# Top-2 experts: adding the experts' rows to the tokens inside the experts' stage

**Trace summary.** The page is one execution under the profiler, slowest core; times in us unless marked ns, Lnnn a source line. Parts: engine busy times, 40 slices in busy tenths (PEclk is TensorE's granted clock), DMA queues, the critical chain, the costliest instruction groups (busy, mean ns, idle before and its releaser), DMA issues. The chain is left out here.

```text
span 2280.6 us, 27515 instructions
## 1 busy us (share of the span) xinstructions
PE 1561.8 (68%) x6887; PEld 1090.1 (48%) x6887; DVE 1618.9 (71%) x4121; ACT 1082.0 (47%) x1608; POOL 923.6 (40%) x773
## 2 busy tenths in 40 slices
PE   3779963858574995557237788857677888867481
PEld 3357751324432774355135556536455665554450
DVE  5327847476621784777976999998559999966688
ACT  2315643553231663225215778846247787743261
POOL 1555760140055576205524354433134544512163
PEclk9979986879687998768679999988889999988595
DMA  7212316000012232100000000000000000000001
GB/s 270 111 63 82 100 56 241 1 0 0 1 38 79 66 99 67 61 1 1 0 37 1 0 0 0 0 0 0 1 1 0 0 0 0 0 0 1 1 0 37
DMA packets 36380, 80.68 MB, mean 35 GB/s; under 512 B 13264, under 2 KB 17360, under 8 KB 35664
## 3 DMA queue, kind: packets, MB, share of 16 engines
q1 hardware_dynamic: 25936, 56.61, 7.0%
q0 software_dynamic: 9216, 19.02, 2.6%
q10 hardware_dynamic: 1152, 4.19, 0.5%
HBM read 39.64 MB, written 40.14 MB: 35 GB/s over the span
## 5 line engine op out<-in xcount | busy, mean ns | idle before, releaser
L2553 PE MATMUL ea_p_s<-e_ikt,ea_iqs 128*128 128x512 f32 x1024 | 283.4, 419 | 53.8 <-ACT ea_relu L2628 46.6
L2628 ACT ACTIVATE ea_relu<-ea_p_s 128x1024 f32<-128x1024 f32 x256 | 251.2, 1027 | 92.6 <-PE ea_p_s L2553 85.4
L2499 POOL TENSOR_TENSOR ea_relu<-ea_relu,e_tiebreak 128x1024 f32<-128x1024 f32 x64 | 150.7, 2375 | 252.5 <-ACT ea_relu L2634 252.5
L2553 PEld LDWEIGHTS ea_p_s<-e_ikt,ea_iqs 128*128 128x128 f32 x1024 | 183.6, 191 | 137.5 <-ACT ea_relu L2628 79.7
L2714 DVE MAX8 ea_cand<-ea_score 128x8 f32<-128x64 f32 x1024 | 180.9, 264 | 7.7 <-DVE ea_score L2707 7.7
L2506 POOL TENSOR_TENSOR ea_relu<-ea_relu 128x1024 f32<-128x1024 f32 x64 | 150.4, 2372 | 0.6 <-ACT ea_relu L2634 0.6
L2559 PE MATMUL ea_p_l<-e_kt,ea_qs 128*128 128x512 f32 x256 | 123.2, 605 | 39.8 <-DVE g_x L2777 39.8
L2634 ACT ACTIVATE ea_relu<-ea_relu,ea_first_weights 128x1024 f32<-128x1024 f32 x128 | 140.0, 1149 | 0.2 <-POOL ea_first_weights L2489 0.2
L2573 PE MATMUL ea_p_l<-ea_probt,e_v 128*128 128x128 f32 x1024 | 126.8, 284 | 7.4 <-ACT ea_probt L2645 7.4
L2567 PE MATMUL ea_p_l<-g_ident,ea_prob 128*128 128x128 f32 x512 | 74.2, 307 | 83.3 <-ACT ea_prob L2638 83.3
L2573 PEld LDWEIGHTS ea_p_l<-ea_probt,e_v 128*128 128x128 f32 x1024 | 121.3, 198 | 18.2 <-ACT ea_probt L2645 17.9
(11 more groups left out here) (712 smaller groups left out, 4357.0 us busy)
## 6 DMA issues: line engine op xcount, KB each, us to landing
x_slots<-early_zeros SPq DMA_DIRECT2D x16, 650.0 KB, 7.0
y_rows<-early_zeros SPq DMA_DIRECT2D x16, 512.0 KB, 7.9
ae_rows<-x_slots SPq DMA_DIRECT2D x8, 650.0 KB, 5.5
ce_rows<-x_slots SPq DMA_DIRECT2D x8, 650.0 KB, 5.3
ae_weights<-w_top SPq DMA_DIRECT2D x16, 256.0 KB, 2.9
ce_weights<-w_top SPq DMA_DIRECT2D x16, 256.0 KB, 2.8
af_w1t<-w1t_top SPq DMA_DIRECT2D x1, 2048.0 KB, 8.7
af_w<-w_top SPq DMA_DIRECT2D x1, 2048.0 KB, 13.7
```

Source lines behind the costliest of these rows:

```text
L2499: nc.gpsimd.tensor_tensor(part, part, tiebreak[:, half * HALF:(half + 1) * HALF], ALU.add).then_inc(pooled.sem, 1)
L2553: last = nc.tensor.matmul(p_s[:, k % 2, c * GROUP:(c + 1) * GROUP], iqs[:, h, :], ikt[:, part, at:at + GROUP], start=(part == 0), stop=(pa ...
L2628: nc.scalar.activation(relu[:, k, :], p_s[:, k % 2, :], ACT.Relu).then_inc(rectified.sem, 1)
```

**Timings so far.**

- time, median of three runs: 2282.61 us (2280.46 to 2282.95)
- profiled execution: 2282.45 us, span 2280.6 us, mean granted TensorE clock 0.862
- busy: PE, DVE, ACT, POOL: 68%, 71%, 47%, 40%
- sends `y_rows<-ae_outs` and `y_rows<-ce_outs` on GpSimd: 80 each, 85.6 and 85.5 us, 1.07 us each
- additions `g_x<-g_x,ac_got` and `g_x<-g_x,cc_got` on VectorE: 8 each, 348.8 to 362.2 us and 913.8 to 927.3 us

**Reference program.**

```
x = x + 0.5 * _L0_ffn_ref(_layernorm(x), ...)     # mixture "a"
x = x + _L0_attn_ref(_layernorm(x), ...)          # "b"
x = x + 0.5 * _L0_ffn_ref(_layernorm(x), ...)     # mixture "c"
x = x + 0.5 * _L1_ffn_ref(_layernorm(x), ...)     # "d"
...
# _L0_ffn_ref, for each expert e:
    x_e = x_flat[idx]                             # up to cap rows of its tokens
    y_e = _ffn(x_e, W1[e], b1[e], W2[e], b2[e])   # gelu(x @ w1 + b1) @ w2 + b2
    w = jnp.where(valid, w_tok[idx], 0.0)
    y_flat = y_flat.at[idx].add(y_e * w[:, None])
    y_flat = jnp.where(overflow[:, None], y_fb, y_flat)
```

**Patch.** The combination's loads, additions and statistics become the tail of the experts' stage, in the same block. SyncE and ScalarE wait until all sends of the stage have landed and then load the planes over the first 64 of the 80 tiles of `outs`; `got` is a view of it. In the last turn TensorE does the back-transposes of the last unit but one before the down products of the last unit.

```diff
-        experts_top2(nc, tag + "e", g, 1 if io else 2)
-        combine_top2(nc, tag + "c", g, x)
+        experts_top2(nc, tag + "e", g, x, 1 if io else 2)
...
+        PART = 8
+        got = outs[:, 0:2 * TILES, :].rearrange("p (k t) d -> p k t d", k=2)
+        loaded = [s.sem(f"loaded{q}") for q in range(TILES // PART)]
+        vdone = s.sem("vdone")
         sent = s.gather_sem("sent")
...
+        planes = g.y_rows[PLANES:YROWS, :].rearrange("(k p t) d -> k p t d", k=2, p=P)
+
+        def load_plane(eng, k):
+            eng.wait_ge(sent, 16 * E * ROWS0)
+            for q in range(TILES // PART):
+                part = slice(q * PART, (q + 1) * PART)
+                eng.dma_start(got[:, k, part, :], planes[k][:, part, :]).then_inc(loaded[q], 16)
...
+            load_plane(sp, 0)        # end of SyncE's part
...
             in_turns(pe, two_experts)
+            out(TURNS - 1, U - 2)
             down(TURNS - 1, U - 1)
-            out(TURNS - 1, U - 2)
             out(TURNS - 1, U - 1)
...
             copy_y(TURNS - 1, U - 1)
+            load_plane(act, 1)
...
             weigh_rows(TURNS - 1, U - 1)
+            link = Chain(dve, vdone)
+            for q in range(TILES // PART):
+                part = slice(q * PART, (q + 1) * PART)
+                dve.wait_ge(loaded[q], 32)
+                for k in range(2):
+                    link(nc.vector.tensor_tensor(x[:, part, :], x[:, part, :], got[:, k, part, :], ALU.add))
+                for t in range(q * PART, (q + 1) * PART):
+                    nc.vector.bn_stats(g.stats[:, t, :], x[:, t, :])
```

More of the change, by code:

```diff
@@ L711, in _, with experts_top2 @@
                 link(nc.vector.scalar_tensor_tensor(share, wt[:, k, :], 0.5, valid[:, :], ALU.mult, ALU.mult))
-def experts_top2(nc, tag, g, clears):
+def experts_top2(nc, tag, g, x, clears):
     w = g.w0
@@ L909, in later_constants @@
     return Beside(fuse_sync, fuse_tensor, hawk_vector, fuse_vector, hawk_scalar)
[L912 to L945, removed]
 HID = 192
```

**Predicted.** It took the kernel to be bound, where changed, by GpSimd's last send, stage close, plane read-back and VectorE's additions; about 4.5 us saved in each of two mixtures, 9 us of 2282.6 us, gave 2274 us, between 2267 and 2281 us.

**Outcome.** The edit saved 0.56% of the run time.

The changed kernel takes 2267.69 us in the median (2266.88 to 2270.4), against 2280.46 us (2277.7 to 2282.95) for the kernel before, run beside it. The ratio is 0.9944, with a 95% interval of 0.9930 to 0.9959: 12.8 us faster, or 9 to 16 us by the interval. The forecast was 2274 us, between 2267 and 2281.

A forecast was written before the change was run, and what follows sets the result against it.

The forecast's parts named there:

- The path: Second mixture, last send to first plane load: an 8.3 us hole in no engine's busy time; VectorE adds only after the read-back.
- the confirmation of the writes and the wake-up: Between last send and first plane load: estimated at 2 to 3 us of the 8.3 us hole, which stay.
- the longer close: Behind the combination, where close and clearing move: up to 1 us added; a close with five semaphores took 0.3 us there.
- the rest of the hole: After the data is out, 0.9 us past issue: 7.4 us of write confirmation, stage close, semaphore clearing and next stage's opening.
- The strongest other side: Confirmation fills nearly the whole hole, saving nothing; clearing twenty more semaphores adds about 1.2 us twice, giving 2285 us.
- The reordering: Last turn: worth nothing, as GpSimd, at 1.26 us a send, reaches rows weighed at 890.47 us only at 898.32 us.

**Why the prediction was right in its mechanism and short in its size.**

- **The main cause.** The kernel became 12.8 us faster (2280.46 to 2267.69 us) because GpSimd's drain at the close of the experts' stage no longer stands between the landing of the last scattered row and the loads that read the rows back. Behind a run of indirect sends that drain took 6.6 us, once in each of two mixtures: the trace of the kernel before records it from 901.98 to 908.56 us, between the last landing at 901.80 us and the first load at 908.80 us. That it is the cause was shown by putting it back: the merged kernel, with its loads released by GpSimd, took 2269.3 us, and 2282.0 us with one drain of GpSimd ahead of the release. The wait from the last send's issue to the first load then rose from 1.34 to 7.91 us. In the changed kernel the drain still runs, from 895.34 to 901.92 us, but beside the loads, issued from 895.18 us on, and the additions behind them.

- **The path** was named rightly: a hole of 8.3 us with no engine busy and the DMA engines idle in ten slices of 0.8 us, which the merged stage can close. It is 1.29 us now, and the 5 us from the loads' issue to the first addition and VectorE's 16.3 us behind it stayed, as said.

- **The step that failed is a size.** Of the 8.3 us the prediction let 2 to 3 us stay, as an estimate for the confirmation of the writes and the wake-up, for which it had no row, and took off up to 1 us for the longer close. By these terms 4.3 to 6.3 us are saved in each mixture; the 4.5 us that it went by is near the lower end, where the middle would have been 5.3 us. The stay measured 1.29 us, the longer close 0.0 us in the first mixture and 0.3 us in the second, so about 7 us and not 4.5 us were saved each time. That is 14 us against the 9 us forecast, with 0.7 us of it given back in three places of 0.1 to 0.3 us. That the 2267.7 us still lay inside the forecast's 2267 to 2281 us, by 0.7 us, is owed to the width of the range. The rows that size the stay were in the trace before, in its DMA view (the last number is the median us from the start of a send's issue to its landing):

```profile
...
y_rows<-ae_outs,ae_name POOLq DMA_INDIRECT x80, 2.4
...
x_slots<-ax_xn,a_slot POOLq DMA_INDIRECT x64, 2.3
...
```

  A send to `y_rows` takes 1.07 us of issue in the mean and one to `x_slots` 0.96 us, so 1.3 us remain in both. The Trainium skill, "Perfetto Trace Analysis", section "DMA Instruction — SWDGE (GPSIMD)", says that the profile ends such an instruction when its descriptors are written and not when the data has moved; the trace agrees, as the DMA engines moved the last send's rows until 901.46 us in the kernel before, where its issue had ended at 900.54 us.

- **What stood in the rest of the hole** was listed, not sized: confirmation, close, clearing, opening. The clearing is no part of it: with twenty semaphores cleared only behind the combination the old kernel took 2283.6 us, a ratio of 1.0000 (0.9988 to 1.0012), and its hole stayed 8.26 us. By the trace of the old kernel the 8.26 us are 1.26 us until the last send has landed, 0.18 us until the drain begins, 6.58 us of drain, and 0.24 us for the meeting of the engines and the opening of the next block.

- **The strongest other side**, in which the confirmation fills nearly the whole hole so that nothing is saved, fell with the trace of the changed kernel: the loads are issued 2.25 us after the start of the last send's issue, and the clearing behind, which it priced at 1.2 us a mixture, lengthened the close by at most 0.3 us. A related rival, that GpSimd itself learns late of the landing, fell too, since letting GpSimd pass the landing on to the loads lengthened the hole by 0.05 us only.

- **The reordering is worth nothing**, as was said. With the old order put back in the changed kernel the time was 2268.4 us, against 2267.7 us, with the two intervals of the ratio on top of each other (0.9922 to 0.9960 and 0.9930 to 0.9959). From the start of the first of GpSimd's last ten sends to the start of the last it is 11.38 us in either order, and the last rows are ready over 7 us before their turn (884.45 us against 891.67 us in the changed kernel).

**What to carry to other kernels.**

Look at what an engine does between its last useful instruction and the meeting of the engines at a stage's end: the profile doesn't count it as busy, though the trace records it, and where a stage ends in scattered sends of GpSimd it was 6.6 us here. Let the readers of the scattered data wait for the sends themselves, in the same block, so that GpSimd closes while others work; moving its wait alone to the readers, with the stages kept apart, left the time as it was (ratio 0.9991, 0.9975 to 1.0006). A hole with all engines idle is best sized from both ends: what must stay (the landing) can be read from a like row of the trace, and the rest is what a change can take.

**What the runs showed of the hardware that was not expected.**

A drain of GpSimd behind 80 indirect sends, all of which had landed, took 6.58 us, and a second one right behind it 0.05 us. So it doesn't wait for the data, and it isn't a fixed price. The other drains of GpSimd in the kernel before narrow down what it pays for. Behind the 64 sends that scatter a mixture's tokens, with no tensor operation of GpSimd among them, it takes 5.28 to 5.29 us; that is 0.083 us a send, against 0.082 us behind the 80 sends. Behind tensor operations without sends a drain ended 0.05 to 0.07 us after the last of them. So in these stages the price comes with the sends, and the two counts suggest that it grows with their number; no run varied the number, and what the drain clears up was not shown.

A like hole stands at another place of both kernels. The timeline of the kernel before, where the second mixture's tokens have been scattered by GpSimd and the experts' stage begins:

```profile
...
722.99 0.97 POOL L563 DMA_INDIRECT x_slots<-cx_xn,c_slot  x1 [0.30 <-issue]
731.24 0.33 SPq L774 DMA_DIRECT2D ce_weights<-w_top  x1
...
```

From 723.96 to 731.24 us that is 7.3 us in which no engine works, and 7.3 us in the kernel after as well. A drain fills most of it: the trace of the kernel before records one of GpSimd from 725.54 to 730.82 us, behind the last landing at 725.27 us. Whether the change can be carried over to this place was not tried.
